# A fused Mamba mixer and ternary FFN on eight cores: all 16 heads of group 0 spread by TensorE, three FFN weight buffers, another order of work

**Profiler page.** How to read it: one execution, slowest core, us unless ns; L and a number is a source line. 1 busy time by engine, 2 the same in 40 slices (tenths; PEclk the granted TensorE clock), 3 DMA queues, 4 the chain that set the end, 5 groups by cost and what they waited for, 6 DMA issues and landing times.

```text
span 330.4 us, 7611 instructions; the slowest of 8 cores (321.5 to 330.4 us)
## 1 busy us (share of the span) xinstructions
PE 298.4 (90%) x2220; PEld 257.9 (78%) x2220; DVE 243.6 (74%) x519; ACT 268.3 (81%) x501; POOL 246.2 (75%) x130
## 2 busy tenths in 40 slices
PE   1799368999999899999999989999899989998994
PEld 0698245989798687989798878979698978887684
DVE  3374173698896869878886979497858877597895
ACT  0595629998998969988998989897998899899552
POOL 3453443969499938999499939997699939996960
PEclk9999856999999999999999999999999999999999
DMA  5989999995999999995898997749956696520000
GB/s 139 281 237 228 279 276 360 259 317 155 235 282 254 331 288 341 222 375 153 290 363 275 281 341 279 242 142 300 343 194 237 164 378 235 174 85 0 1 2 32
DMA packets 21063, 77.40 MB, mean 234 GB/s; under 512 B 2976, under 2 KB 4640, under 8 KB 19744
## 3 DMA queue, kind: packets, MB, share of 16 engines
q1 hardware_dynamic: 18576, 65.32, 64.1%
q0 software_dynamic: 1728, 11.01, 10.0%
q10 hardware_dynamic: 720, 0.59, 1.1%
HBM read 76.59 MB, written 0.33 MB: 233 GB/s over the span
## 4 chain that ended last, share of the span: by engine, by line
PE 64%; DMA 12%; ACT 10%; issue 5%; DVE 4%; POOL 1%; ACTq 1%; DVEq 0%; POOLq 0%
PE p_x L1105 22%; PE p_o L1136 9%; PE p_g L1122 7%; DMA cum_rows_dram<-cum_rows 5%; PE p_bc L1088 5%; PE p_y_own L1215 5%; PE p_bc L1233 4%; DMA ffn_w<-in_up_t 4%; PE p_y_prev L1206 4%; PE p_t L1175 3%; DMA prev_flag_col<-in_prev_flag 3%; ACT w_hi L469 2%; ACT L490 2%; PE p_t L1182 2%; PE p_bc L1245 2%
## 5 line engine op out<-in xcount | busy, mean ns | idle before, releaser
L375 POOL TENSOR_TENSOR w_lo<-w_raw,w_hi 128x1024 fp32r<-128x1024 f32 (+1 forms) x96 | 232.8, 2448 | 72.1 <-ACT w_hi L469 71.9
L469 ACT ACTIVATE w_hi<-w_raw 128x1024 fp32r<-128x1024 f32 (+1 forms) x97 | 98.5, 1052 | 7.6 <-DMA cum_rows_dram<-cum_rows 6.4
L756 DVE SCALAR_TENSOR_TENSOR x_conv<-p_x,conv_cols,x_conv 128x255 f32<-128x255 f32 (+2 forms) x192 | 77.5, 472 | 17.2 <-ACT x_conv L481 17.2
L1105 PE MATMUL p_x<-xn_hi,w_hi 128*128 128x256 f32 x256 | 74.0, 289 | 0.7 <-DVE x_conv L756 0.7
L1105 PE MATMUL p_x<-xn_hi,w_lo 128*128 128x256 f32 x256 | 72.4, 283 | 0.0
L1105 PE MATMUL p_x<-xn_lo,w_hi 128*128 128x256 f32 x256 | 72.4, 283 | 0.0
L1105 PEld LDWEIGHTS p_x<-xn_hi,w_hi 128*128 128x128 f32 x256 | 48.9, 191 | 1.8 <-issue 1.0
L1105 PEld LDWEIGHTS p_x<-xn_lo,w_hi 128*128 128x128 f32 x256 | 49.0, 191 | 0.3
L1105 PEld LDWEIGHTS p_x<-xn_hi,w_lo 128*128 128x128 f32 x256 | 49.0, 191 | 0.0
L522 ACT ACTIVATE decay<-decay,dt_by_token 128x128 f32<-128x128 f32 x120 | 35.9, 392 | 6.2 <-DMA decay<-cum_rows_dram 6.2
L481 ACT ACTIVATE x_conv<-p_x,conv_bias,conv_cols 128x256 f32<-128x256 f32 x64 | 32.6, 565 | 8.8 <-PE p_x L1105 8.8
(11 more groups left out here) (161 smaller groups left out, 559.1 us busy)
## 6 DMA issues: line engine op xcount, KB each, us to landing
w_raw<-in_w_items SPq DMA_DIRECT2D x104, 512.0 KB, 10.6
decay<-cum_rows_dram SPq DMA_DIRECT2D x7, 1024.0 KB, 9.0
ffn_w<-in_gate_t POOLq DMA_DIRECT2D x4, 896.0 KB, 10.5
ffn_w<-in_up_t POOLq DMA_DIRECT2D x4, 896.0 KB, 11.6
ffn_w<-in_down_t POOLq DMA_DIRECT2D x3, 1024.0 KB, 7.4
ffn_scale<-in_gate_s SPq DMA_DIRECT2D x4, 224.0 KB, 14.2
ffn_scale<-in_up_s SPq DMA_DIRECT2D x4, 224.0 KB, 6.9
x_tok<-in_x SPq DMA_DIRECT2D x2, 256.0 KB, 3.0
```

Of the source, the lines that this page charges most:

```text
L375: pool.tensor_tensor(lo_ring[n % NRING][:, cs], raw(n), whi[PLACE[n] % NSPLIT][:, cs].bitcast(F32), ALU.subtract).then_inc(lo_pool, 1)
L469: act.activation(whi[PLACE[n] % NSPLIT][:, cs], raw(n), ACT.Copy).then_inc(w_hi_done, 1)
L756: dve.scalar_tensor_tensor(dst[:, s:], src[:, 0:n - s], cw[:, col, TAPS - 1 - s:TAPS - s], dst[:, s:], ALU.mult, ALU.add).then_inc(taps, 1)
L1105: last = pe.matmul(bank[:, t * T:(t + 1) * T], w[:, ks], a[:, k, :], start=k == 0 and m == 0, stop=k == KH - 1 and m == 2)
```

**Timings so far.**

- Measured time: 340.79 us, median of 3 (329.14, 340.79, 359.04)
- Profiled execution: 331.95 us; span of the slowest core 330.4 us
- Spans of cores 0 to 7, us: 321.9, 330.4, 321.5, 330.4, 328.7, 324.0, 324.1, 322.8
- Mean granted TensorE clock, cores 0 to 7: 0.984, 0.972, 0.995, 0.974, 1.000, 0.994, 0.988, 0.984
- Busy, core 1: TensorE 298.4 us (90%), ScalarE 268.3 (81%), GpSimd 246.2 (75%), VectorE 243.6 (74%)
- 40 to 60 us, core 1: TensorE busy 15.57 us, clock 0.60
- 40 to 60 us, core 2: TensorE busy 17.95 us, clock 0.91
- 300 to 330.4 us, core 1: TensorE busy 23.81 us
- DMA: 77.40 MB, mean 234 GB/s

**Task.**

```python
xn = layernorm(x)                                   # (4, 256, 512)
# mixer: DIN 8192 = 128 heads x 64, 8 groups of 16 heads, state 128
z, xBC, dt = split(xn @ in_proj_w.T)                # 18560 rows of weights
xBC = silu(conv4(xBC) + conv_b)                     # causal, 4 taps, per channel
dt  = softplus(dt + dt_bias);  A = -exp(A_log)
y   = ssd(x, dt, A, B, C) + D * x                   # decay exp(cum_i - cum_j) per head
y   = groupnorm(y * silu(z)) * norm_w               # 8 groups of 1024
s   = y @ out_proj_w.T
# FFN with ternary weights, 1792 wide
g   = silu((silu(xn @ gate_w.T) * (xn @ up_w.T)) @ down_w.T)
out = x + s * g
```

**Patch.** Group 0: `first_rows` and `first_exponents` run four times, 4 heads each, through two PSUM banks; the load of heads 8 to 15 is gone. The first load through memory is now that of group 1; `store_rows` is issued later, and weight items 15 and 16 are loaded before SyncE waits for it. The FFN weights have three buffers. VectorE also splits item 7. The lists of work of ScalarE, VectorE, GpSimd and TensorE are reordered in the first two steps, in the loop and in the last steps.

```diff
-FIRST_DIRECT = 8
-BY_VECTOR = (3,)
+DIRECT = 4
+NFB = 3
+AHEAD = 2
+BY_VECTOR = (3, 7)
...
-        wf = [sb(f"ffn_w{n}", [P, UT * HID], F32R) for n in range(2)]
+        wf = [sb(f"ffn_w{n}", [P, UT * HID], F32R) for n in range(NFB)]
... SyncE
-                    if g == 1:
-                        sp.wait_ge(rows_stored, 16)
...
-                    ahead = [n for n in step_items(s + 1) if n >= NRING]
+                    ahead = [n for n in step_items(s + 1) if n >= NRING + AHEAD]
+                    if s == 1:
+                        for n in range(NRING, NRING + AHEAD):
+                            weights(n)
+                        sp.wait_ge(rows_stored, 16)
+                        decay_rows(1)
... GpSimd
+                ffn_load(0)
+                low(6)
+                low(9)
+                low(10)
+                low(11)
                 ffn_load(1)
+                low(12)
+                ffn_load(2)
+                low(13)
+                low(14)
... ScalarE
-                def first_exponents():
-
-                    act.wait_ge(dt_done, 1)
-                    act.wait_ge(rows_mm, 1)
-                    for h in range(FIRST_DIRECT):
-                        last = act.activation(lm[0][:, h, :], (po, pyo)[h // 4][:, h % 4 * OWN:(h % 4 + 1) * OWN], ACT.Relu,
+                def first_exponents(k):
+
+                    if k == 0:
+                        act.wait_ge(dt_done, 1)
+                    act.wait_ge(rows_mm, k + 1)
+                    for i in range(DIRECT):
+                        h = k * DIRECT + i
+                        last = act.activation(lm[0][:, h, :], (po, pyo)[k % 2][:, i * OWN:(i + 1) * OWN], ACT.Relu,
                                               bias=cum[:, h:h + 1], scale=-1.0)
                     last.then_inc(under, 1)
...
-                def first_decay_rows():
-
-                    act.wait_ge(rows_stored, 16)
-                    act.dma_start(flat(lm[0][:, FIRST_DIRECT:HPG, :]),
-                                  cum_dram[FIRST_DIRECT:HPG, :].rearrange("h t -> (h t)")
-                                  .partition_broadcast(P)).then_inc(cum_in[0], 16)
... ScalarE, steps 0 and 1, new order
+                high(4)
                 act.wait_ge(convp_in, 32)
                 first_tap(0)
+                high(5)
+                high(6)
+                high(7)
+                first_exponents(0)
+                first_tap(block_of(0, 0))
+                first_exponents(1)
+                first_tap(block_of(0, 1))
+                first_decays(0)
+                high(9)
                 store_rows()
                 start_decays()
+                silu_conv(0)
+                silu_conv(block_of(0, 0))
+                first_exponents(2)
+                first_tap(block_of(1, 0))
+                silu_conv(block_of(0, 1))
+                first_exponents(3)
+                high(10)
+                high(11)
+                first_tap(block_of(1, 1))
+                silu_conv(block_of(1, 0))
+                high(12)
+                ffn_high(0)
+                high(13)
+                high(14)
+                first_decays(1)
+                gate(0)
+                ffn_silu(0)
+                exponents(1)
... TensorE
+                def first_rows(k):
+                    if k == 0:
+                        pe.wait_ge(rows_done, 1)
+                    after(pe, under, k - 1)
+                    for i in range(DIRECT):
+                        h = k * DIRECT + i
+                        last = pe.matmul((po, pyo)[k % 2][:, i * OWN:(i + 1) * OWN],
                                          ident[:, h:h + 1].broadcast_to([P, P]), cum_rows[:, :], start=True, stop=True)
                     last.then_inc(rows_mm, 1)
...
+                project_bc(0)
+                project(0, 0)
                 dt_transposes()
+                first_rows(0)
+                first_rows(1)
+                project(0, 1)
                 suffix_sums()
+                first_rows(2)
+                first_rows(3)
+                project(1, 0)
+                gram(0)
+                gate(0)
+                project(1, 1)
+                x_transposes(0, prev)
+                x_transposes(0, own)
+                ffn(0)
+                from_own(0)
+                from_prev(0)
...
                     if s % 2 == 0:
+                        project(a, 0)
                         project_bc(a // 2)
-                        project(a, 0)
                         y_transposes(c)
...
```

More of the change, by code:

```diff
@@ L216, in build @@
             sem(n) for n in ("y_transposed", "y_hi_done", "y_lo_done", "out_mm", "group_added"))
-        wf_in = [sem(f"ffn_w_in{n}") for n in range(2)]
+        wf_in = [sem(f"ffn_w_in{n}") for n in range(NFB)]
         scale_in = [sem(f"ffn_scale_in{n}") for n in range(2)]
@@ L352, in _ @@
                             ffn_scale(s - FFN_FROM + 1)
-                        if (s + 1) // 2 < G:
+                        if 2 <= (s + 1) // 2 < G:
                             decay_rows((s + 1) // 2)
@@ L378, in ffn_load @@
                 def ffn_load(w):
-                    if w >= 2:
-                        pool.wait_ge(f_mm, ffn_weight_item(w - 2) + 1)
+                    if w >= NFB:
+                        pool.wait_ge(f_mm, ffn_weight_item(w - NFB) + 1)
                     if w < FPROJ:
-                        dst, src = wf[w % 2][:, 0:KH * FC], (gate_t, up_t)[w % 2][w // 2, :, :]
+                        dst, src = wf[w % NFB][:, 0:KH * FC], (gate_t, up_t)[w % 2][w // 2, :, :]
                     else:
                         j = w - FPROJ
-                        dst, src = wf[w % 2][:, 0:ffn_tiles(j) * HID], down_t[:, j * UT * HID:(j * UT + ffn_tiles(j)) * HID]
-                    pool.dma_start(dst, src).then_inc(wf_in[w % 2], 16)
+                        dst, src = wf[w % NFB][:, 0:ffn_tiles(j) * HID], down_t[:, j * UT * HID:(j * UT + ffn_tiles(j)) * HID]
+                    pool.dma_start(dst, src).then_inc(wf_in[w % NFB], 16)
                 def ffn_loads(s):
                     f = s - 1 - FFN_FROM
-                    if 0 <= f < FFN_ITEMS and ffn_weight(f) is not None and ffn_weight(f) + 2 < NFW:
-                        ffn_load(ffn_weight(f) + 2)
+                    if 0 <= f < FFN_ITEMS and ffn_weight(f) is not None and ffn_weight(f) + NFB < NFW:
+                        ffn_load(ffn_weight(f) + NFB)
                 def y_rstd(g):
@@ L417, in _ @@
                 low(0)
-                for n in step_items(0):
-                    low(n)
+                low(2)
+                low(4)
+                low(5)
                 ffn_load(0)
-                for n in step_items(1):
-                    low(n)
+                low(6)
+                low(9)
+                low(10)
+                low(11)
                 ffn_load(1)
[L425 to L429, removed]
+                low(12)
+                ffn_load(2)
+                low(13)
+                low(14)
                 for s in range(2, UNITS - 1):
@@ L433, in _ @@
                     if s % 2 == 0:
-                        ffn_loads(s)
                         for n in ahead[0:6]:
                             low(n)
+                        ffn_loads(s)
                     else:
-                        for n in ahead[0:2]:
-                            low(n)
                         y_rstd(c // 2)
-                        for n in ahead[2:5]:
+                        for n in ahead[0:3]:
                             low(n)
                         ffn_loads(s)
-                        for n in ahead[5:7]:
+                        for n in ahead[3:7]:
                             low(n)
@@ L448, in _ @@
                 ahead = step_items(UNITS) + step_items(UNITS + 1)
-                for n in ahead[0:2]:
+                for n in ahead[0:4]:
                     low(n)
                 y_rstd(w // 2)
[L452 to L455, removed]
+                for n in ahead[4:6]:
                     low(n)
                 y_rstd(u // 2)
+                ffn_loads(UNITS - 1)
             @block.scalar
@@ L517, in exponents @@
                 def exponents(g):
-                    act.wait_ge(cum_in[g % 2], 16 * (g // 2 + 1))
-                    for h in range(0 if g else FIRST_DIRECT, HPG):
+                    act.wait_ge(cum_in[g % 2], 16 * ((g + 1) // 2))
+                    for h in range(HPG):
                         at = g * HPG + h
@@ L535, in decays, with first_decays @@
                 def decays(g):
[L536 to L543, removed]
+                    act.wait_ge(under, HPG // DIRECT + g)
+                    act.activation(lm[g % 2][:, :, :], lm[g % 2][:, :, :], ACT.Exp, scale=-1.0).then_inc(decay, 1)
+                def first_decays(half):
+                    act.wait_ge(under, HPU // DIRECT * (half + 1))
+                    part = lm[0][:, half * HPU:(half + 1) * HPU, :]
```

(183 more changed lines are left out.)

**Estimate beforehand.** It took TensorE to bound the kernel late, with gains only at 20 to 60 us: at most 10.4 us idle plus about 6 for clock, less 2 and 2, about 12; 330.4 less 12 is 318 us, between 311 and 331.

**Effect.** Run time went up by 19.2%.

The changed kernel took 394.56 us, median of 4 runs (392.06 to 396.97), against 335.6 us for the kernel before in the same comparison (329.14 to 359.04). The ratio is 1.1924, with a 95% interval of 1.1843 to 1.2006: 19% slower. The profiled execution took 392.06 us, with a span of 390.5 us on core 1.

What follows compares the result with a forecast made beforehand.

Steps and rivals of the forecast that it cites:

- A new order of work can win only about 1 us in 40: Late in the kernel, TensorE was busy 39.03 of 40 us, so reordering there could win only about 1 us.
- its sum: Slowest core: 10.4 us idle time plus about 6 us clock, less 2 for matmuls and 2 for later rows: about 12.
- small stops in each step: Part of the strongest opposing case: the new orders add small stops in each step; no separate size given.
- case against itself: Group 1's row wait moves wholly before step 2, clock falls again, gain is lost, new orders add stops: 333 us.
- ScalarE's two stops at the start: Between 20 and 60 us, ScalarE's idle 6.38 and 6.22 us delayed splits and taps TensorE needed; both would go.
- The later rows: Ahead of step 2's convolutions, ScalarE would wait for group 1's later-stored rows; about 2 us taken off the gain.
- The gain of 12 us: Net win on core 1, from the start between 20 and 60 us: about 12 us off 330.4 us.

**Why the prediction was wrong.**

**The main cause, which the prediction did not have.** It expected 318 us; the time was 394.56 us. VectorE multiplies the decays of eight heads by the gram matrix, 128x1024 numbers with both operands in SBUF, once per step. In the changed kernel GpSimd makes up to nine low parts of weights in a row without a pause (21.00 us), and a product that comes while the first of them is being made stands until the run is over: 19.9 us in place of 1.22. VectorE works in order, so the convolutions, the low parts of y and the variance stand behind it; TensorE waits 63.2 us for them on the slowest core, and its granted clock falls (0.74 from 100 to 120 us). That core had five long products, and two steps took it 49.2 us in place of 36.4. When GpSimd was made to wait for the product at one place, with all new lists left in, every product of the loop took 1.22 us and the kernel 338.04 us, 2% over the kernel before (ratio 1.0202) in place of 19%.

It is the second operand in SBUF that bears on this by the Trainium skill, page "SBUF — State Buffer": a VectorE instruction with two SBUF inputs contends with a GpSimd instruction that reads SBUF (section "Who interferes with whom"), and whichever of the two starts first has the shared ports for its whole instruction (section "SBUF: two separate sides"). The trace agrees on who is affected: in the same stretch, with GpSimd busy, VectorE's sum of a PSUM bank and one SBUF tile at 86.90 us took 0.69 us, as elsewhere. It differs in how long: not one split of 2.35 us but nine in a row went ahead of the waiting product. No run here changed the product's operands or moved it to another engine, so that its second operand is what makes it wait rests on the page and on this comparison; that it waits for GpSimd is shown by the run with the pause.

**"A new order of work can win only about 1 us in 40": the step that failed.** The prediction took this from the loop of the kernel before, where TensorE was busy 39.03 of 40 us. It read that as a floor in both directions and put the new lists of the loop into its sum at nothing; "small stops in each step" stood only in its case against itself, which ended at 333 us. That term was the error: the runs showed some 60 us of waits for VectorE in their place. A saturated engine bounds what an order can win, not what it can lose. The sign was in the trace of before, on core 1, VectorE and then GpSimd:
```profile
133.10 3.43 DVE L771 TENSOR_TENSOR decay<-decay,gram_own 128x1024 f32<-128x1024 f32 x1
```
```profile
128.39 7.05 POOL L375 TENSOR_TENSOR w_lo<-w_raw,w_hi 128x1024 fp32r<-128x1024 f32 x3
135.39 0.59 POOL L387 DMA_DIRECT2D ffn_w<-in_up_t  x1
```
In the early rounds of the loop the product took 3.43 us in place of 1.22 and ended (136.53 us) 1.1 us behind the end of a split (135.44 us). These 2.2 us of waiting were off the critical path.

**Both lists are needed for the loss.** GpSimd's new list moves the FFN load and the root (the small power that the group norm needs), so that ten splits stand together and the product comes just behind the issue of the load that heads them, where with the older list it never came at that place. ScalarE's new list makes high parts early enough that GpSimd need not stop for one. The changed kernel with ScalarE's older loop list took 328.03 us (ratio 1.0009) with products of at most 9.07 us; with GpSimd's older one it took 320.76 us (ratio 0.9807) with products of at most 3.0 us. The start, the third buffer and the last steps are not to blame: with the four older loop lists the kernel took 335.97 us (328.2 to 364.66; the kernel before in the same comparison 325.65 to 340.53), with no product over 3.5 us. A single line of GpSimd's list, the FFN load put back ahead of six splits, did not cure it (391.6 us).

**The start was read rightly.** The prediction said that ScalarE's two stops at the start (6.38 us and 6.22 us, for a store and a load of cumulative rows) held TensorE up, and that they would go. They did: from 20 to 60 us TensorE was busy 35.06 us at full clock on core 1, after 29.63 us with the clock at 0.60 in half of it, and the output product of step 2 began 8 us earlier (60.31 us in place of 68.06).

**The later rows: near what was allowed.** The prediction took off 2 us because ScalarE would wait for the rows of group 1, which are stored later. It waited 2.81 us on core 1, and under 1 us on the other seven. The way named as the strongest to the other side, this wait in front of step 2 with the clock falling again and a total of 333 us, did not bring the loss. In small it exists: in the changed kernel with GpSimd's older list only core 4 waited for these rows (2.84 us), its clock was 0.91 from 60 to 80 us where the other seven had 1.00, and it was the slowest, 320.2 us beside 315.2 to 318.1.

**The gain of 12 us.** The nearest kernel without the long products, the change with GpSimd's older list, is 1.9% faster, about 6 us of 330. That is half of the 12 us. With all four older loop lists the cores of the profiled execution ended at 318.7 to 321.6 us and one at 326.7; with only GpSimd's older one, at 315.2 to 320.2. One execution of each suggests some 3 us for the new loop lists of the other three engines, which the sum had at nothing; how the rest divides between the start, the third buffer and the last steps was not tried singly.

**What to carry to other kernels.**

Before reordering the list of GpSimd, look for VectorE instructions with two SBUF operands, and ask how long GpSimd will run without a stop at that time and whether it has just issued a DMA (below); an engine made more efficient by having its input ready early loses the pauses that another engine lived on. In a profile, a VectorE instruction with several durations for one shape, ending its own length behind the end of a GpSimd run, is such a wait booked as busy time. One semaphore wait of GpSimd on that instruction, at the right place, takes the risk away; here it left the kernel 2% slower than before. GpSimd's older list, which needs no pause, left it 1.9% faster.

**What the runs showed of the hardware that was not expected.**

- The waiting product was passed over between GpSimd instructions: 9 splits, 21.00 us, and with a DMA issue of 0.57 us among them it waited on (20.47 us). Real stops of GpSimd of 0.84 and 0.88 us for a semaphore let it in.
- A run without stops is not enough for the long wait. On every core of the changed kernel the product of one late step got in at the first boundary between two splits. On core 1 it waited for one split only and took 3.15 us, inside a run of eight:
```profile
338.01 3.15 DVE L757 TENSOR_TENSOR decay<-decay,gram_own 128x1024 f32<-128x1024 f32 x1
```
```profile
330.62 19.91 POOL L380 TENSOR_TENSOR w_lo<-w_raw,w_hi 128x1024 fp32r<-128x1024 f32 x8
```
- What tells the cases apart is what GpSimd did just before. In the profiled executions of all eight kernels, 131 products were passed over at the end of a split, and each had come while GpSimd made the first split behind the issue of an FFN load. Where GpSimd had to stop behind that split (28 times), and once besides, the product got in at its end. A product that came during any other split always got in at its end: 160 times ahead of an issue, as at 133.10 us in the kernel before, 92 times ahead of another split, and 32 times ahead of a stop. So the issue of 0.57 us did not help a product that already stood. This is a count over eight kernels, not an experiment on the issue alone; why the issue matters stays open.
- The cost is uneven among equal cores: three to five long products in one execution, 359.3 to 390.5 us, so the slowest core shows more of it than the others. How often it happened depended on when the first long product came, on core 0 at 160.61 us, on core 1 at 88.37; from then on every second product was long, until 312 us on core 0 and 338 us on core 1. What brings the first one was not tried.
